# The up products of a fused adapter and feed-forward kernel, five groups behind the first product in place of six

## The chip, the cores and the metric

The kernel runs on one core of a Trainium2 chip. The metric is the device time of one execution in microseconds (us); beside it stands the span of one profiled execution, which is what the trace covers. The engines are called as in the profile: PE (TensorE matmul), PEld (its weight loads), DVE (VectorE), ACT (ScalarE), POOL (GpSimd) and SP (SyncE, which here only issues DMAs).

## What is computed

Every one of 8 batches picks one of 16 weight matrices by its adapter id. The product with that matrix goes through a feed-forward network with 16 heads of 64 channels, whose channels are permuted first and put back at the end, and the input is added. Cut to what matters:

```python
y = einsum('bsi,boi->bso', x, weight[adapter_ids])      # 8 x 256 x 1024, f32
t = y.reshape(2048, 1024)[:, perm].reshape(2048, 16, 64)
t = gelu(einsum('bhd,hdm->bhm', t, up), approximate=False)   # 64 -> 256 per head
t = einsum('bhm,hmd->bhd', t, down)                          # 256 -> 64 per head
out = x + t.reshape(2048, 1024)[:, argsort(perm)].reshape(8, 256, 1024)
```

## The kernel before

**Two streams of work on PE.** The first product runs in 32 units (`lora_unit`, g = 0 to 31), each 256 output columns of one batch; two units make a group, so a batch takes two groups and there are 16 groups (j = 0 to 15). The feed-forward part runs in 32 units of its own (f = 0 to 31), each two heads for 512 tokens. Two of them make a pair, p = 0 to 15: the up product of a pair (`up_unit`, lines 504, 507, 510), then gelu on ACT (`gelu`, line 301), then the down product (`down_unit`, line 525). Eight feed-forward units belong to one chunk of two batches.

**The order is written out by hand.** Each engine has its own program with a loop over the same j. On PE a turn j is: the two first-product units of group j, the up product of pair j - LEAD, the down product of pair j - LEAD - 1. With LEAD = 6 the first up product follows group 6, the first down product follows group 7. The last seven turns (j = 16 to 22) have no first product left, only up and down products. `UP_GROUPS` says in which turns ACT and DVE split the up weights (`up_high`, line 278, `up_low`, line 366), `UP_AFTER` and `DOWN_AFTER` after which weight block SP issues the loads of up and down weights.

**Matmul inputs are split.** The first product and the up product work on a high part (a copy on ACT in a shorter format) and a low part (the rest, a subtraction on DVE): `w_high`/`w_low` (lines 267, 355), `x_high`/`x_low` (273, 360; in odd turns), `t_high`/`t_low` (291, 371).

**The way from the first product to the up product goes through HBM.** DVE sums the two parts of a unit out of PSUM (`y_sum`, line 379), ACT parks the result with a DMA in the HBM tensor `y_rows` (`y_park`, line 284), and POOL gathers permuted rows of it with an indirect DMA (`gather_t`, line 235). The first gather of a chunk waits until all eight units of the chunk are parked. The last unit of chunk c is in group 4c + 3.

**POOL's queue** is one fixed list of indirect DMAs, per pair: two gathers of t, two scatters of finished rows (`scatter`, line 245, after `add_x`, line 385, on DVE), two gathers of rows of x (`gather_rows`, line 241). An instruction that waits holds back all behind it. The gathers of pair 12 (f = 24, 25), the first of the last chunk, wait for the parked block of unit 31; all that stands behind them up to the last scatter (f = 31) comes after that.

**Order within a turn.** On ACT: `x_high`, `t_high` of the pair whose up product is in this turn, `w_high` of unit 2j + 2, `y_park` of both units, `gelu` of the pair, `w_high` of unit 2j + 3. On DVE: `add_x` of the pair whose down product was in the turn before, `w_low` of unit 2j + 1, `x_low`, `t_low`, `y_sum` of unit 2j, `w_low` of unit 2j + 2, in two turns `up_low`, `y_sum` of unit 2j + 1. The four PSUM buffers are shared by both streams. Hence two waits on PE: the second up unit of a pair waits for `y_sum` of the group just before it (line 492), and the first unit of the next group waits for `gelu` of the pair's first unit (line 467).

Of the kernel before, what the change touches and what calls it, by code (L numbers as in the profile page):

```python
# [45 lines left out]

PAIR, LEAD = 2, 6
L_GROUPS = NL // PAIR  # L50
PAIRS = NF // PAIR
GROUPS = PAIRS + LEAD + 1
UP_GROUPS = (4, 5)
UP_HEADS = FU // len(UP_GROUPS)
UP_AFTER, DOWN_AFTER = 7, 9


def build(nc, x_cols, x_rows, w, up, down, perm, ids, out_rows):
# [3 lines left out]
    with ctx:  # L62
# [198 lines left out]
        def _(act):  # L261
# [13 lines left out]
            def up_high(n):  # L275
                f = slice(n * UP_HEADS, (n + 1) * UP_HEADS)
                act.wait_ge(up_in, 16)
                nc.scalar.activation(up_hi[:, f, :], up_raw[:, f, :], ACT.Copy).then_inc(up_hi_done, 1)

            def y_park(g):  # L280
                row = (g // LU) * D + (g % LPB) * OU
                tok = (g // LPB % BC) * S
                act.wait_ge(y_summed, OT * (g + 1))
                act.dma_start(y_rows[row:row + OU, tok:tok + S].rearrange("(o p) s -> p o s", o=OT),
                              y_out[:, g % YS, :, :]).then_inc(y_parked[g % YS], 16)
# [7 lines left out]
            def gelu(f):  # L293
                if f == 0:

                    act.wait_ge(up_lo_done, len(UP_GROUPS))
                if f >= HS:
# [32 lines left out]
            for j in range(GROUPS):  # L330
                if j < L_GROUPS:
# [6 lines left out]
                    y_park(PAIR * j)  # L338
                    if j in UP_GROUPS:
                        up_high(UP_GROUPS.index(j))  # L340
                    y_park(PAIR * j + 1)
# [8 lines left out]
        def _(dve):  # L350
            def w_low(g):
                for n in range(2):
                    k = slice(n * HALF, (n + 1) * HALF)
                    dve.wait_ge(w_hi_done, 2 * (g - PAIR) + n + 1)
                    nc.vector.tensor_tensor(w_lo[:, g % WS, k, :], w_raw[:, g % WRAW, k, :],  # L355
                                            w_hi[:, g % WS, k, :].bitcast(F32), ALU.subtract).then_inc(w_lo_done, 1)
# [6 lines left out]
            def up_low(n):  # L363
                f = slice(n * UP_HEADS, (n + 1) * UP_HEADS)
                dve.wait_ge(up_hi_done, n + 1)
                nc.vector.tensor_tensor(up_lo[:, f, :], up_raw[:, f, :], up_hi[:, f, :].bitcast(F32),
                                        ALU.subtract).then_inc(up_lo_done, 1)
# [6 lines left out]
            def y_sum(g):  # L374
                if g >= YS:
                    dve.wait_ge(y_parked[g % YS], 16 * (g // YS))
                for o in range(OT):
                    dve.wait_ge(lora_done, OT * g + o + 1)
                    nc.vector.tensor_reduce(y_out[:, g % YS, o, :], y_bank(g, o).rearrange("p c s -> p s c"),  # L379
                                            mybir.AxisListType.X, ALU.add).then_inc(y_summed, 1)  # L380
# [29 lines left out]
            for j in range(GROUPS):  # L410
# [3 lines left out]
                if j < L_GROUPS:  # L414
# [7 lines left out]
                    if j + 1 < L_GROUPS:  # L422
                        w_low(PAIR * (j + 1))
                    if j in UP_GROUPS:
                        up_low(UP_GROUPS.index(j))
                    y_sum(PAIR * j + 1)
# [145 lines left out]
```

## Time and profile before

| | us |
|---|---|
| median of 3 runs (302.99 to 303.82) | 303.16 |
| the profiled execution's own time | 303.74 |
| its span in the trace | 301.9 |
| PE busy | 294.5 |
| DVE busy | 177.5 |
| ACT busy | 159.1 |
| POOL busy | 118.5 |

The granted clock of TensorE was 9 or more tenths of full speed in all 40 slices of the span. PE is busy in nearly all of the span, but a matmul's end is modelled and matmuls overlap, so its busy share alone doesn't say that it sets the time; the waits on it do. An engine with a low share can still set the end if the stretch in which it has its work is short.

### The profile page before, as it was taken

What the parts mean: (1) busy time and instruction counts of PE and PEld (TensorE: products, weight loads), DVE (VectorE), ACT (ScalarE), POOL (GpSimd) and SP (SyncE); (2) the same over time, 40 slices, a digit from 0 to 9 for tenths busy, and PEclk for the clock granted to TensorE, in tenths of its full rate; (3) what the DMA queues carried; (4) which work ended last, traced back from release to release, by engine and by line L of the source; (5) the groups of instructions that cost most, each with busy time, mean ns of one, the idle gap of its engine ahead of it and who ended that gap; (6) DMA issues with size and microseconds to landing.
All of it is one profiled execution on the core that took longest, in us unless ns stands there. A gap on an engine that the chain in (4) does not pass through costs nothing. (4 is left out here: it accounts for less than half of the span.)

```text
span 301.9 us, 4314 instructions
## 1 busy us (share of the span) xinstructions
PE 294.5 (98%) x1672; PEld 211.8 (70%) x1672; DVE 177.5 (59%) x210; ACT 159.1 (53%) x179; POOL 118.5 (39%) x104
## 2 busy tenths in 40 slices
PE   8999999999999999999999999999999999999994
PEld 3788888888878758587685867858587685544440
DVE  2778769779765856294753937459283723343332
ACT  4637335346539272763529453392733407777740
POOL 2000000068460037273542604648171504777753
PEclk9999999999999999999999999999999999999999
DMA  5999999999997958869593783968244133566643
GB/s 188 336 424 421 422 419 406 304 334 382 381 390 253 310 185 301 292 232 359 194 352 151 282 278 129 346 234 282 91 150 128 69 106 104 178 196 200 213 156 139
DMA packets 23779, 77.87 MB, mean 258 GB/s; under 512 B 2896, under 2 KB 11472, under 8 KB 18768
## 3 DMA queue, kind: packets, MB, share of 16 engines
q1 hardware_dynamic: 6912, 43.39, 38.9%
q0 software_dynamic: 7712, 25.18, 24.2%
q10 hardware_dynamic: 9136, 9.05, 8.5%
q8 instruction: 13, 0.21, 0.3%
q14 instruction: 6, 0.05, 0.0%
HBM read 60.82 MB, written 16.78 MB: 257 GB/s over the span
## 5 line engine op out<-in xcount | busy, mean ns | idle before, releaser
L476 PE MATMUL ps<-x_pair,w_hi 128*128 128x512 f32 x480 | 171.1, 401 | 0.6 <-issue 0.3
L477 PE MATMUL ps<-x_pair,w_lo 128*128 128x256 f32 x480 | 134.8, 281 | 0.0
L476 PEld LDWEIGHTS ps<-x_pair,w_hi 128*128 128x128 f32 x480 | 90.2, 188 | 29.8 <-issue 7.2
L301 ACT ACTIVATE hidden<-ps 128x1024 f32<-128x1024 f32 x64 | 61.0, 1029 | 65.8 <-PE ps L510 60.1
L267 ACT ACTIVATE w_hi<-w_raw 128x1024 fp32r<-128x1024 f32 x60 | 60.4, 1060 | 59.1 <-PE ps L477 31.7
L477 PEld LDWEIGHTS ps<-x_pair,w_lo 128*128 128x128 f32 x480 | 90.7, 189 | 0.0
L235 POOL DMA_INDIRECT t_raw<-y_rows,idx x32 | 39.3, 1228 | 112.9 <-DMA y_rows<-y_out 100.9
L355 DVE TENSOR_TENSOR w_lo<-w_raw,w_hi 128x1024 fp32r<-128x1024 f32 x60 | 70.7, 1220 | 17.7 <-ACT w_hi L267 17.7
L525 PE MATMUL ps<-hidden,down_sb 128*64 128x512 f32 x256 | 58.2, 598 | 0.0
L245 POOL DMA_INDIRECT out_rows<-rows,idx x32 | 36.8, 1150 | 54.6 <-DVE rows L385 50.4
L379 DVE TENSOR_REDUCE y_out<-ps 128x256 f32<-128x512 f32 x64 | 42.6, 685 | 20.8 <-PE ps L477 20.8
L385 DVE TENSOR_TENSOR rows<-ps,rows 128x512 f32<-128x512 f32 x32 | 21.5, 689 | 48.4 <-PE ps L525 48.4
L241 POOL DMA_INDIRECT rows<-x_rows,idx x32 | 40.4, 1264 | 9.8 <-issue 9.8
L525 PEld LDWEIGHTS ps<-hidden,down_sb 128*64 128x64 f32 x256 | 17.0, 136 | 33.3 <-issue 33.0
L371 DVE TENSOR_TENSOR t_lo<-t_raw,t_hi 128x512 fp32r<-128x512 f32 x32 | 21.2, 688 | 24.5 <-ACT t_hi L291 24.5
L504 PE MATMUL ps<-t_hi,up_hi 64*128 64x512 f32 x128 | 27.3, 420 | 0.6 <-issue 0.6
L507 PE MATMUL ps<-t_lo,up_hi 64*128 64x512 f32 x128 | 25.5, 391 | 0.0
L510 PE MATMUL ps<-t_hi,up_lo 64*128 64x512 f32 x128 | 25.5, 388 | 0.0
L504 PEld LDWEIGHTS ps<-t_hi,up_hi 64*128 64x128 f32 x128 | 12.3, 184 | 10.7 <-issue 7.9
L291 ACT ACTIVATE t_hi<-t_raw 128x512 fp32r<-128x512 f32 x32 | 19.3, 643 | 0.0
L360 DVE TENSOR_TENSOR x_pair<-x_raw,x_pair 128x2048 fp32r<-128x2048 f32 x7 | 16.0, 2290 | 1.6 <-ACT x_pair L273 1.6
L510 PEld LDWEIGHTS ps<-t_hi,up_lo 64*128 64x128 f32 x128 | 12.3, 184 | 2.6
(23 smaller groups left out, 82.8 us busy)
## 6 DMA issues: line engine op xcount, KB each, us to landing
w_raw<-w SPq DMA_DIRECT2D x30, 1024.0 KB, 7.6
y_rows<-y_out ACTq DMA_DIRECT2D x32, 256.0 KB, 6.8
x_raw<-x_cols SPq DMA_DIRECT2D x7, 1024.0 KB, 7.7
w_raw<-w SPq DMA_DIRECT2D x4, 256.0 KB, 5.2
hidden<-up SPq DMA_DIRECT2D x1, 1024.0 KB, 10.0
down_sb<-down SPq DMA_DIRECT2D x1, 1024.0 KB, 10.9
w_raw<-w SPq DMA_DIRECT2D x2, 384.0 KB, 6.9
x_raw<-x_cols ACTq DMA_DIRECT2D x2, 256.0 KB, 3.1
```

What stands on the lines that cost most here:

```text
L235: nc.gpsimd.indirect_dma_start(t_raw[:, f % TG, :], None, y_rows[0:D * (chunk + 1), :], rows_of(f)).then_inc(t_in[f % TG], 16)
L241: nc.gpsimd.indirect_dma_start(rows[:, f % XR, :], None, x_rows, rows_of(f)).then_inc(rows_in[f % XR], 16)
L245: nc.gpsimd.indirect_dma_start(out_rows, rows_of(f), rows[:, f % XR, :], None).then_inc(out_written[f % XR], 16)
L267: nc.scalar.activation(w_hi[:, g % WS, k, :], w_raw[:, g % WRAW, k, :], ACT.Copy).then_inc(w_hi_done, 1)
L301: nc.scalar.activation(hidden[:, f % HS, m, :, :], up_banks(f, m)[:, :, :], ACT.Gelu).then_inc(gelu_done, 1)
L355: nc.vector.tensor_tensor(w_lo[:, g % WS, k, :], w_raw[:, g % WRAW, k, :], w_hi[:, g % WS, k, :].bitcast(F32), ALU.subtract).then_inc(w_lo ...
L379: nc.vector.tensor_reduce(y_out[:, g % YS, o, :], y_bank(g, o).rearrange("p c s -> p s c"), mybir.AxisListType.X, ALU.add).then_inc(y_summ ...
L476: nc.tensor.matmul(acc, w_hi[:, ws, k, col], x_pair[:, xs, k, :, :], start=(k == 0), stop=False)
L477: last = nc.tensor.matmul(acc[:, 0, :], w_lo[:, ws, k, col], x_hi[:, xs, k, :], start=False, stop=(k == KT - 1))
L504: nc.tensor.matmul(acc[:, h, :], up_hi[own, f % FU, col], t_hi[own, ts, :], start=True, stop=False)
L510: last = nc.tensor.matmul(acc[:, h, :], up_lo[own, f % FU, col], t_hi[own, ts, :], start=False, stop=True)
L525: last = nc.tensor.matmul(acc[h * DH:(h + 1) * DH, :], down_sb[:, 2 * (f % FU) + h, m, :], hidden[:, f % HS, m, h, :], start=(m == 0), sto ...
```

## The change

Five numbers change. `LEAD` becomes 5, so every up and down product runs one turn earlier relative to the first product, and the loops have 22 turns in place of 23. Since PSUM buffers are chosen by the turn, each pair keeps the same relation to its neighbours. `UP_GROUPS` becomes (3, 4), and the loads of up and down weights are issued after weight blocks 6 and 8. The number of instructions on each engine stays the same, and so does the order of POOL's queue.

```diff
-PAIR, LEAD = 2, 6
+PAIR, LEAD = 2, 5
 L_GROUPS = NL // PAIR
 PAIRS = NF // PAIR
 GROUPS = PAIRS + LEAD + 1
-UP_GROUPS = (4, 5)
+UP_GROUPS = (3, 4)
 UP_HEADS = FU // len(UP_GROUPS)
-UP_AFTER, DOWN_AFTER = 7, 9
+UP_AFTER, DOWN_AFTER = 6, 8
```

On DVE, in turn 5 (first row: `w_low` of unit 11, then `x_low`; last row: `w_low` of unit 13 in the next turn), - is before and + is after:

```order
 L355 TENSOR_TENSOR w_lo<-w_raw,w_hi 128x1024 x2
 L360 TENSOR_TENSOR x_pair<-x_raw,x_pair 128x8x256
+L371 TENSOR_TENSOR t_lo<-t_raw,t_hi 128x512 x2
 L379 TENSOR_REDUCE y_out<-ps 128x256 x2
 L355 TENSOR_TENSOR w_lo<-w_raw,w_hi 128x1024 x2
-L366 TENSOR_TENSOR up_lo<-hidden,up_hi 128x1024
 L379 TENSOR_REDUCE y_out<-ps 128x256 x2
 L355 TENSOR_TENSOR w_lo<-w_raw,w_hi 128x1024 x2
```

The two `t_low` of pair 0 now stand ahead of `y_sum` of unit 10, and `up_low` has left the turn.

On ACT, the same turn 5 (second row: `x_high` of batch 3):

```order
 L267 ACTIVATE w_hi<-w_raw 128x1024 x2
 L273 ACTIVATE x_pair<-x_raw 128x8x256
+L291 ACTIVATE t_hi<-t_raw 128x512 x2
 L267 ACTIVATE w_hi<-w_raw 128x1024 x2
-L284 DMA y_rows<-y_out 128x2x256
-L278 ACTIVATE up_hi<-hidden 128x1024
-L284 DMA y_rows<-y_out 128x2x256
+L284 DMA y_rows<-y_out 128x2x256 x2
+L301 ACTIVATE hidden<-ps 128x1024 x4
 L267 ACTIVATE w_hi<-w_raw 128x1024 x2
```

The gelu of pair 0 comes one turn earlier, behind the parking of unit 11, and the first `t_high` comes before `w_high` of unit 12.

On DVE at the end of the program, where only adds and `t_low` are left:

```order
 L385 TENSOR_TENSOR rows<-ps,rows 128x512 x2
 L371 TENSOR_TENSOR t_lo<-t_raw,t_hi 128x512 x2
-L385 TENSOR_TENSOR rows<-ps,rows 128x512 x2
-L371 TENSOR_TENSOR t_lo<-t_raw,t_hi 128x512 x2
 L385 TENSOR_TENSOR rows<-ps,rows 128x512 x6
 L62 UNCONDITIONAL_BRANCH
```

One pair fewer is left behind the last group of the first product: five pairs in place of six.

## Rows read from the trace of the kernel before

**Rows 1.** The page's engines: busy us, share of the span, instructions.

```profile
PE 294.5 (98%) x1672; PEld 211.8 (70%) x1672; DVE 177.5 (59%) x210; ACT 159.1 (53%) x179; POOL 118.5 (39%) x104
```

**Rows 2.** Timeline of PE, groups 1 to 7: start, length, instruction, idle before it.

```profile
19.48 0.50 PE L476 MATMUL ps<-x_pair,w_hi 128*128 128x512 f32 x1 [0.28 <-DVE w_lo L355]
...
87.58 0.50 PE L504 MATMUL ps<-t_hi,up_hi 64*128 64x512 f32 x2
...
90.92 0.47 PE L476 MATMUL ps<-x_pair,w_hi 128*128 128x512 f32 x1 [0.31 <-issue]
...
102.38 0.50 PE L504 MATMUL ps<-t_hi,up_hi 64*128 64x512 f32 x2
...
106.22 0.65 PE L525 MATMUL ps<-hidden,down_sb 128*64 128x512 f32 x2
```

**Rows 3.** Timeline of PE from the end of group 15 on.

```profile
247.74 0.50 PE L504 MATMUL ps<-t_hi,up_hi 64*128 64x512 f32 x2
...
261.04 0.50 PE L504 MATMUL ps<-t_hi,up_hi 64*128 64x512 f32 x2
...
264.02 0.65 PE L525 MATMUL ps<-hidden,down_sb 128*64 128x512 f32 x2
...
267.60 0.50 PE L504 MATMUL ps<-t_hi,up_hi 64*128 64x512 f32 x2
```

**Rows 4.** All waits, by engine and line: us in total, times, longest.

```profile
ACT w_hi L267 <- DMA w_raw<-w: 1.6, 1, 1.6
```

**Rows 5.** Timeline of DVE, turn 5 and the end of turn 6.

```profile
73.52 2.41 DVE L355 TENSOR_TENSOR w_lo<-w_raw,w_hi 128x1024 fp32r<-128x1024 f32 x2
75.86 1.21 DVE L366 TENSOR_TENSOR up_lo<-hidden,up_hi 128x1024 fp32r<-128x1024 f32 x1
77.00 1.27 DVE L379 TENSOR_REDUCE y_out<-ps 128x256 f32<-128x512 f32 x2
...
87.69 0.69 DVE L379 TENSOR_REDUCE y_out<-ps 128x256 f32<-128x512 f32 x1 [0.19 <-PE ps L477]
```

**Rows 6.** Timeline of ACT: parking of unit 7, first copy of t, first gelus.

```profile
54.50 0.37 ACTq L284 DMA_DIRECT2D y_rows<-y_out  x1
...
80.69 0.61 ACT L291 ACTIVATE t_hi<-t_raw 128x512 fp32r<-128x512 f32 x1
...
88.88 3.77 ACT L301 ACTIVATE hidden<-ps 128x1024 f32<-128x1024 f32 x4 [4.77 <-PE ps L510]
```

**Rows 7.** Timeline of POOL: the first two gathers of t.

```profile
62.11 1.76 POOL L235 DMA_INDIRECT t_raw<-y_rows,idx  x1 [56.48 <-DMA y_rows<-y_out]
64.18 0.96 POOL L235 DMA_INDIRECT t_raw<-y_rows,idx  x1 [0.30 <-issue]
```

**Rows 8.** DMA issues, us to landing: second gather, a late gather; parked blocks.

```profile
t_raw<-y_rows,idx POOLq DMA_INDIRECT x1, 7.7
...
t_raw<-y_rows,idx POOLq DMA_INDIRECT x1, 3.5
...
DMA to landing us min/median/max: 2.2/6.6/13.9
```

**Rows 9.** Timeline of POOL, with one row of DVE, behind the first product's end.

```profile
251.57 1.46 POOL L235 DMA_INDIRECT t_raw<-y_rows,idx  x1 [9.45 <-DMA y_rows<-y_out]
...
255.44 1.00 POOL L245 DMA_INDIRECT out_rows<-rows,idx  x1 [1.15 <-DVE rows L385]
...
257.86 0.69 DVE L371 TENSOR_TENSOR t_lo<-t_raw,t_hi 128x512 fp32r<-128x512 f32 x1 [2.10 <-ACT t_hi L291]
258.04 1.37 POOL L241 DMA_INDIRECT rows<-x_rows,idx  x1 [0.30 <-issue]
...
276.91 0.95 POOL L235 DMA_INDIRECT t_raw<-y_rows,idx  x1 [0.30 <-issue]
...
293.31 0.97 POOL L245 DMA_INDIRECT out_rows<-rows,idx  x1 [2.27 <-DVE rows L385]
...
298.46 0.97 POOL L245 DMA_INDIRECT out_rows<-rows,idx  x1 [0.75 <-DVE rows L385]
```

## The prediction

> **What bounds the kernel now.** I read four things in this order: the engines, the timeline of PE, what surrounds each of its waits on DVE, ACT and POOL, and POOL's queue at the end.
>
> PE is busy in 98% of the span [rows 1]. That it also sets the time shows in the regularity of its row. Six groups of the first product take 87.58 - 19.48 = 68.1 us [rows 2], 11.35 each, with nothing between. At the end, where no first product is left, a pair of up and down products takes 267.60 - 261.04 = 6.56 us, of it 264.02 - 261.04 = 2.98 for the up product [rows 3]. PE really waits in two places only, at the first two up products: they take 90.92 - 87.58 = 3.34 and 106.22 - 102.38 = 3.84 us against 2.98 [rows 2], so 0.36 and 0.86 are waits, 1.22 together.
>
> All work on PE stays, and none is done faster. A shift of LEAD can therefore gain at most about these 1.22 us, and otherwise only open new waits or push another engine past PE at the end. The second is where to look: POOL. Its gathers for the last chunk can't start before the last block of the first product is parked, at 251.57 [rows 9], 3.83 us after the first product's end at 247.74 [rows 3]. From there its queue runs without a wait worth naming until 291.04 (293.31 less the 2.27 of waiting) [rows 9]. Only then does POOL wait for PE again, 2.27 us before scatter 28 and 0.75 before the last one [rows 9]. So POOL, at 39% of the span, has about three us to spare in the last 50.
>
> **The change part by part.**
>
> *The end, on PE.* One up and one down product more now lie ahead of the end of group 15, so that end moves from 247.74 to 247.74 + 6.56 = 254.30, and five pairs in place of six come behind it. PE's own end doesn't move by this: a pair costs the same on either side. Value zero.
>
> *The end, on POOL.* The gate of POOL's last run moves with group 15: 251.57 + 6.56 = 258.13. What stands behind it is unchanged, 33 indirect DMAs up to the last scatter. Before, the first 29 took 291.04 - 251.57 = 39.47 us. One wait in there goes: scatter 16 waited 1.15 in place of the usual gap of 0.30 [rows 9], since its add came late; now pair 8 is done a turn earlier. That leaves 39.47 - 0.85 = 38.62. Then come 0.30 and the last four scatters, whose adds will be there, at 1.00 + 0.30 each [rows 9]. The last starts at 258.13 + 38.62 + 0.30 + 3 x 1.30 = 300.95, against 298.46 [rows 9]: **+2.5 us**. POOL has become the engine that ends last, and the path from the last scatter to the end of the span (301.9 - 298.46 = 3.44) stays as it is.
>
> Bounds: if the wait of scatter 16 stays in another form, +3.35. If no instruction of POOL were drawn out, the 8 gathers of t, 16 scatters and 9 gathers of x left would step by 0.95 to 1.00 plus 0.30 [rows 9], about 41 us from first to last start in place of 42.8: +0.7. I take +2.5, since the same instructions ran in the same order beside the same DVE work.
>
> Why some are drawn out is visible: a gather of x at 258.04 took 1.37 us, and DVE ran a subtraction of t with both operands in SBUF from 257.86 to 258.55 [rows 9]; the gather ended at 259.41, 0.86 behind the subtraction, not much less than a whole undisturbed length of 0.97. The Trainium skill, page "SBUF — State Buffer", section "Who interferes with whom", says that a two-input VectorE instruction contends with GpSimd's reads of SBUF but, as an inference, not with the making of DMA descriptors. By that, the subtraction isn't what stretches the gather; if nothing stretched it, the end would cost the 0.7 of the lower bound in place of 2.5. The row speaks against the rule here.
>
> *The end, PE held by late gathers.* The gather of f = 30 stood at 276.91 [rows 9], and its up product three pairs after 267.60 [rows 3], at 287.28: 10.4 us between. Now the gather comes 6.56 - 0.85 = 5.7 later and the up product doesn't, so 4.7 are left for landing, 3.5 [rows 8], copy, 0.61 [rows 6], and subtraction, 0.69 [rows 9]: 4.8. So PE may be held there, by about one us once the second unit and the gelus between are counted, and by up to 4.3 if a landing took the 7.7 of the busy stretch [rows 8]. The one us is hidden: without it, the last scatter's add would be ready 2.5 us before POOL reaches it.
>
> *The first pair.* The up product of pair 0 now follows group 5, at 76.2 (19.48 + 5 x 11.35), and its data have one group less. Step by step: splitting half of the up weights in turn 3 puts 1.21 us [rows 5] ahead of `y_sum` of unit 7, so the parking at 54.50 [rows 6] and the first gather at 62.11 move by about 1.2, the second gather from 64.18 [rows 7] to 65.4. It lands 7.7 later [rows 8], at 73.1; copy 0.61 and subtraction 0.69 make 74.4. On DVE, `y_sum` of unit 10 (1.27), `w_low` of unit 12 (2.41) and `y_sum` of unit 11 (1.27) [rows 5] are queued behind that subtraction: 79.3. For that last sum wait the second up unit on PE (a PSUM buffer) and, on ACT, the parking of unit 11, behind which the first gelu is queued; the next group on PE waits for the gelu. In the trace this tail took from 88.38 (87.69 + 0.69) [rows 5] to 90.92 [rows 2], 2.54, gelu at 88.88 [rows 6] included. So group 6 starts at 81.8, where 76.2 + 2.98 = 79.2 would have been free of waits: 2.6 us. The two waits of before, 1.22, go: the second up product now stands before a down product, which covers gelu, and in an even turn without `x_low`. Net **+1.4 us**.
>
> Bounds: if t is there in time, DVE sets it. Turn 5 then swaps `up_low`, 1.21, for two subtractions of t, 0.69 each, so the sum of unit 11 ends near the 78.3 (77.00 + 1.27) of before [rows 5], group 6 at 80.8: net +0.4. Upwards, a parked block took 6.6 in the median and 13.9 at most [rows 8]; one two us later than before makes the net +3.4.
>
> *Loads.* Up and down weights are issued one weight block earlier on SP's queue, about 1 MB each ahead of blocks 7 and 9. Cover: ACT waited for a weight block once, 1.6 us, in the whole span [rows 4], elsewhere for sums or PE. I take zero; without the cover, the same 1.6 once.
>
> *Chunks 1 and 2.* Between the last block of a chunk and its first up product there is still one whole group with a pair before and after it, over 30 us. Zero.
>
> **Sum.** +1.4 at the first pair moves everything behind it, POOL's gate too, and +2.5 comes on top: +3.9. The profiled execution would take 303.74 + 3.9 = 307.6 with a span of about 305.8. It lay 0.58 above the median of the runs, so against the median: 303.16 + 3.9 = 307.06, rounded to 307.0.
>
> **The rivals.**
> - *Only one of the two costs, or both at their low bounds.* The first pair at +0.4 and the end at +2.5 make 306.1; 1.4 and 0.7 make 305.3; 0.4 and 0.7 make 304.3. For it: DVE's own order, not the gather, may be the later in turn 5 by a small margin. Against it: the landing of 7.7 is a row of the same stretch.
> - *Late data hold PE as well.* A parked block or a gather two us later than in the rows gives the first pair +3.4, and a lasting wait at scatter 16 the end +3.35: 303.16 + 6.75 = 309.9. For it: landings reach 13.9 [rows 8]. Against: the queue is emptier at 56 us, once both weight loads are over.
> - *POOL keeps pace (no slower than before).* If under pressure every instruction of POOL took the shortest gather's 0.95 + 0.30, the last start would be 3.83 + 32 x 1.25 = 43.8 us behind the end of group 15, where the unchanged last start, 298.46 - 254.30 = 44.2, needs no more: nothing lost at the end. The first gathers too would be issued 0.8 sooner (0.95 in place of 1.76 [rows 7]), and the first pair falls to about +0.5: 303.7. It decides from a mean step of 1.26 us down. Against: no scatter is shorter than 0.97, and the mean step of before was 38.62 / 29 = 1.33. The rule quoted above is the same rival by another reason, with the chance that I give here.
> - *The waits of before go and nothing comes*: 303.16 - 1.2 = 301.9. It would need the sum of unit 11 ended by 77.7, before DVE can have it.
>
> **How the numbers follow.** Forecast with both costs near their value, 305.6 to 308.4: 0.56. Low bounds, 304.1 to 305.6: 0.16. Late data, above 308.4: 0.17. POOL keeps pace, 303.7: 0.08. Faster: 0.03. The range takes in the low bounds from 304.2 and late data up to 309.4; it leaves out the last two cases and the far end of late data. About 0.3%, 0.9 us, is what a measurement of this kernel can tell from no change. So faster 0.03, same 0.08, slower 0.89.
>
> **What would show it.** In the trace after: group 6 starting near 81.8 with PE idle inside the first up product, the second one without idle time; POOL's gather of the last chunk near 259.5 and no wait before scatters 28 to 31; DVE's last add done some two us before the last scatter starts. It is wrong if POOL waits for DVE before its last scatters as before, or if the first pair runs without a wait on PE.

## The result, and the profile after

The changed kernel took 307.20 us in the median of 10 runs (304.98 to 309.45), the kernel before on the same occasions 303.72 (302.99 to 304.74): 3.5 us or 1.1% slower, ratio 1.0112 with a 95% interval of 1.0074 to 1.0151. The forecast was 307.0, in a range of 304.2 to 309.4. The profiled execution took 307.33 with a span of 305.5, 3.6 more than before. Its runs also spread over 4.5 us, where those of before spread over 1.8.

PE does the same work; its share falls because the span grows (compare [rows 1]):

```profile
PE 295.2 (97%) x1672; PEld 211.5 (69%) x1672; DVE 177.0 (58%) x210; ACT 159.3 (52%) x179; POOL 110.7 (36%) x104
```

**At the first pair.** The timeline of PE after, to be read beside [rows 2]:

```profile
76.17 0.50 PE L504 MATMUL ps<-t_hi,up_hi 64*128 64x512 f32 x2
...
78.31 0.50 PE L504 MATMUL ps<-t_hi,up_hi 64*128 64x512 f32 x2 [0.48 <-DVE y_out L379]
...
80.86 0.47 PE L476 MATMUL ps<-x_pair,w_hi 128*128 128x512 f32 x1 [0.89 <-ACT hidden L301]
...
92.13 0.50 PE L504 MATMUL ps<-t_hi,up_hi 64*128 64x512 f32 x2
...
95.09 3.65 PE L525 MATMUL ps<-hidden,down_sb 128*64 128x512 f32 x16
```

The first up product takes 80.86 - 76.17 = 4.69 us, the second 95.09 - 92.13 = 2.96, in place of 3.34 and 3.84. Together they cost 0.47 more than before. Both waits carry the names that the prediction gave them, the sum on DVE and then gelu on ACT. What set them shows on DVE in turn 5 (beside [rows 5]), on ACT, where t arrives, and on POOL (beside [rows 7]):

```profile
70.01 2.29 DVE L360 TENSOR_TENSOR x_pair<-x_raw,x_pair 128x2048 fp32r<-128x2048 f32 x1 [0.40 <-ACT x_pair L273]
72.22 1.28 DVE L371 TENSOR_TENSOR t_lo<-t_raw,t_hi 128x512 fp32r<-128x512 f32 x2
73.42 1.28 DVE L379 TENSOR_REDUCE y_out<-ps 128x256 f32<-128x512 f32 x2
74.62 2.35 DVE L355 TENSOR_TENSOR w_lo<-w_raw,w_hi 128x1024 fp32r<-128x1024 f32 x2
76.89 1.28 DVE L379 TENSOR_REDUCE y_out<-ps 128x256 f32<-128x512 f32 x2
```

```profile
55.52 0.37 ACTq L284 DMA_DIRECT2D y_rows<-y_out  x1
...
71.08 1.38 ACT L291 ACTIVATE t_hi<-t_raw 128x512 fp32r<-128x512 f32 x2 [1.11 <-DMA t_raw<-y_rows,idx]
```

```profile
61.96 1.88 POOL L235 DMA_INDIRECT t_raw<-y_rows,idx  x1 [55.77 <-DMA y_rows<-y_out]
64.15 0.96 POOL L235 DMA_INDIRECT t_raw<-y_rows,idx  x1 [0.30 <-issue]
```

DVE has no gap from 70.01 to the end of the sum at 78.17: the data were there when it came to them, though by a small margin. The second copy of t ended at 72.46 (71.08 + 1.38), and the subtraction that needs it began some 0.4 us later. Unit 7 was parked 1.0 us later (55.52 against 54.50), but the gather followed it sooner, so the first gather started at 61.96, no later than the 62.11 of before.

**At the end.** POOL behind the gate, beside [rows 9]:

```profile
258.49 1.47 POOL L235 DMA_INDIRECT t_raw<-y_rows,idx  x1 [27.53 <-DMA y_rows<-y_out]
...
282.30 0.95 POOL L235 DMA_INDIRECT t_raw<-y_rows,idx  x1 [0.31 <-issue]
...
295.13 0.97 POOL L245 DMA_INDIRECT out_rows<-rows,idx  x1 [0.31 <-issue]
296.90 0.97 POOL L245 DMA_INDIRECT out_rows<-rows,idx  x1 [0.80 <-DVE rows L385]
...
302.05 0.97 POOL L245 DMA_INDIRECT out_rows<-rows,idx  x1 [0.75 <-DVE rows L385]
```

The gate is where it was expected, 3.83 us behind the end of group 15 at 254.66. But POOL waits again before its last four scatters, 0.5 us longer than its usual gap before the first of them. It is PE that ends last, and PE has been held. The waits on PE in the last two pairs, the ACT and DVE rows that release them, and the landing of the gather of unit 30:

```profile
281.05 0.50 PE L504 MATMUL ps<-t_hi,up_hi 64*128 64x512 f32 x2
...
283.20 0.50 PE L504 MATMUL ps<-t_hi,up_hi 64*128 64x512 f32 x2 [0.48 <-issue]
...
284.78 3.65 PE L525 MATMUL ps<-hidden,down_sb 128*64 128x512 f32 x16
...
288.98 0.50 PE L504 MATMUL ps<-t_hi,up_hi 64*128 64x512 f32 x2 [0.55 <-ACT hidden L301]
...
292.30 0.50 PE L504 MATMUL ps<-t_hi,up_hi 64*128 64x512 f32 x2 [1.51 <-issue]
...
293.88 6.66 PE L525 MATMUL ps<-hidden,down_sb 128*64 128x512 f32 x30
```

```profile
278.20 0.63 ACT L291 ACTIVATE t_hi<-t_raw 128x512 fp32r<-128x512 f32 x1 [0.69 <-DMA t_raw<-y_rows,idx]
...
287.30 0.63 ACT L291 ACTIVATE t_hi<-t_raw 128x512 fp32r<-128x512 f32 x1 [3.23 <-DMA t_raw<-y_rows,idx]
287.83 1.92 ACT L301 ACTIVATE hidden<-ps 128x1024 f32<-128x1024 f32 x2
289.64 0.63 ACT L291 ACTIVATE t_hi<-t_raw 128x512 fp32r<-128x512 f32 x1
```

```profile
281.81 1.28 DVE L385 TENSOR_TENSOR rows<-ps,rows 128x512 f32<-128x512 f32 x2
...
287.96 0.69 DVE L371 TENSOR_TENSOR t_lo<-t_raw,t_hi 128x512 fp32r<-128x512 f32 x1 [4.87 <-ACT t_hi L291]
290.30 0.69 DVE L371 TENSOR_TENSOR t_lo<-t_raw,t_hi 128x512 fp32r<-128x512 f32 x1 [1.65 <-ACT t_hi L291]
290.91 1.28 DVE L385 TENSOR_TENSOR rows<-ps,rows 128x512 f32<-128x512 f32 x2
```

```profile
t_raw<-y_rows,idx POOLq DMA_INDIRECT x1, 5.0
```

Pair 14's up product takes 284.78 - 281.05 = 3.73 in place of 2.98. The down product behind it and the wait after it take 288.98 - 284.78 = 4.20 in place of 3.58, and pair 15's up product 293.88 - 288.98 = 4.90. That is 0.75 + 0.62 + 1.92 = 3.3 us of waiting. ACT stands 3.23 us for the gather of unit 30, which was issued at 282.30 and landed 5.0 us later. At 283.20 and 292.30 the profile names no releaser ("issue"). The program has the second up unit of a pair wait there for two adds on DVE, which stand behind the pair's second subtraction of t, and they end 0.1 us before it starts: at 283.09 for units 24 and 25 (281.81 + 1.28), at 292.19 for units 26 and 27 (290.91 + 1.28). With 0.47 at the first pair this makes 3.8, less 0.1 by which PE's first group began earlier, and the last scatter starts 302.05 - 298.46 = 3.6 later.

### The profile page after: what moved, and what is told of

Same layout as the page of the kernel before. It is cut to its first block and busy times, and to the rows that moved or that the text cites. A ratio compares the mean times of both kernels' runs of the same rounds, so it can differ in the third digit from the quotient of the medians.

```text
span 305.5 us, 4316 instructions
## 1 busy us (share of the span) xinstructions
PE 295.2 (97%) x1672; PEld 211.5 (69%) x1672; DVE 177.0 (58%) x210; ACT 159.3 (52%) x179; POOL 110.7 (36%) x104
## 5 line engine op out<-in xcount | busy, mean ns | idle before, releaser
L235 POOL DMA_INDIRECT t_raw<-y_rows,idx x32 | 34.3, 1071 | 156.0 <-DMA y_rows<-y_out 147.5
L245 POOL DMA_INDIRECT out_rows<-rows,idx x32 | 38.3, 1196 | 22.3 <-DVE rows L385 15.6
L241 POOL DMA_INDIRECT rows<-x_rows,idx x32 | 36.2, 1131 | 9.7 <-issue 9.7
```

The source lines that it names most:

```text
L235: nc.gpsimd.indirect_dma_start(t_raw[:, f % TG, :], None, y_rows[0:D * (chunk + 1), :], rows_of(f)).then_inc(t_in[f % TG], 16)
L241: nc.gpsimd.indirect_dma_start(rows[:, f % XR, :], None, x_rows, rows_of(f)).then_inc(rows_in[f % XR], 16)
L245: nc.gpsimd.indirect_dma_start(out_rows, rows_of(f), rows[:, f % XR, :], None).then_inc(out_written[f % XR], 16)
```

## The experiments

Two readings of the end had to be told apart: gathers that come too late behind POOL's gate and hold PE, or POOL's run as such. For the first pair: DVE's queue, or the arrival of t.

**1. Four DMAs out of the run behind the gate.** The changed kernel, POOL's loop:

```diff
+                late = p > -2 and (2 * p + 4) % FU == 0
-                for f in (2 * p + 4, 2 * p + 5):
+                for f in () if late else (2 * p + 4, 2 * p + 5):
                     if f < NF:
                         gather_t(f)
 ...
+                for f in (2 * p + 4, 2 * p + 5) if late else ():
+                    if f < NF:
+                        gather_t(f)
```

> The changed kernel, with one edit in POOL's queue: in the turns in which the gathers of t wait for a new chunk (pairs 4, 8 and 12), the two scatters and the two gathers of x stand ahead of those gathers. So four indirect DMAs leave the run behind the last gate and use the time in which POOL waits. Theory (the loss at the end is that the gathers of pairs 14 and 15 come too late behind the gate, and PE waits for them): the gathers of pair 15 are issued some 5 us earlier than 282.3, ACT waits for none of them, the tail's pairs on PE take 6.6 us each, PE ends near 297.7 in place of 301.0, and the time falls by 3 us, to about 304.2. Rival (those gathers land late because of traffic on the DMA engines, whatever POOL's queue does): pair 15 is held nearly as before, under 1 us gained. What is left against the kernel before is then the wait at the first pair, 0.5 us.

Measured: 303.87 us (10 runs, 303.38 to 305.08) against 303.37 before, ratio 1.0022 (1.0005 to 1.0039). The waits of ACT for a gather of t shrink to one:

```profile
ACT t_hi L295 <- DMA t_raw<-y_rows,idx: 0.2, 1, 0.2
```

Before its last four scatters POOL waits 2.31 and three times 0.75 us, as in the kernel before. The loss at the end is gone, and the spread of the runs with it (1.7 us); the 0.5 left is the first pair's. So the end's whole loss hangs on what stands behind the gate.

**2. The same DMAs, gathers of t first.** The changed kernel:

```diff
+                early = {10: (24, 25, 26, 27), 11: (28, 29), 12: (30, 31), 13: ()}
-                for f in (2 * p + 4, 2 * p + 5):
+                for f in early.get(p, (2 * p + 4, 2 * p + 5)):
```

> The changed kernel, with the gathers of t of the last chunk moved ahead among themselves: units 24 to 27 directly behind the gate, 28 and 29 a round later, 30 and 31 one round earlier than now; the number of indirect DMAs behind the gate stays. It separates POOL's total run from the place of its gathers of t. Theory (late gathers hold PE): PE is held no more, but POOL's 33 DMAs now end last; by their lengths in the changed kernel (37.6 us for the first 29, then 0.3 and three steps of 1.3) the last scatter starts at about 300.3 in place of 302.05: 1.7 us gained, with no wait of POOL before the last scatters. Rival (POOL's total run alone sets the end): no change, within 0.3 us.

Measured: 305.50 us (4 runs, 305.16 to 306.01) against 303.37, ratio 1.0064 (1.0040 to 1.0089). The last four pairs' up products on PE take 2.95 to 3.00 us. POOL now ends last, with no wait before its last scatters:

```profile
299.46 0.97 POOL L245 DMA_INDIRECT out_rows<-rows,idx  x1 [0.30 <-issue]
300.73 0.97 POOL L245 DMA_INDIRECT out_rows<-rows,idx  x1 [0.30 <-issue]
```

This is the run that the prediction had put at the end, and it is worth 305.50 - 303.87 = 1.6 us against the first experiment. The change itself lost that much and, through late gathers, 1.7 more (307.20 - 305.50; the two stem from different occasions, so the split is good to some tenths).

**3. The adds between the two subtractions.** The changed kernel, DVE in the last two turns with t:

```diff
                     for f in down_of(j - 1):
                         add_x(f)
+                    if j == PAIRS - 1 + LEAD:
+                        t_low(NF - 1)
 ...
                     for f in up_of(j):
-                        t_low(f + PAIR)
+                        if f + PAIR < NF - 1:
+                            t_low(f + PAIR)
```

> The changed kernel, with one edit on DVE near the end: the adds of units 26 and 27 stand between the two subtractions of t of the last pair, not behind both. Theory: the late gather of the last pair costs PE more than its own lateness, since the two adds are queued behind the second subtraction and free the PSUM buffer that the second up unit of the pair needs; in the changed kernel that unit started at 292.30, right behind the adds' end at 292.19. With the edit the adds end near 289.9 and the unit starts near 291.1: 1.2 us gained at the end. Rival (the second unit waits for its own t, or for gelu): no gain, within 0.3 us.

PE and DVE at the last pair:

```profile
290.69 0.50 PE L507 MATMUL ps<-t_hi,up_hi 64*128 64x512 f32 x2 [0.86 <-ACT hidden L301]
...
292.76 0.50 PE L507 MATMUL ps<-t_hi,up_hi 64*128 64x512 f32 x2 [0.28 <-DVE t_lo L371]
```

```profile
290.27 1.28 DVE L385 TENSOR_TENSOR rows<-ps,rows 128x512 f32<-128x512 f32 x2
292.01 0.69 DVE L371 TENSOR_TENSOR t_lo<-t_raw,t_hi 128x512 fp32r<-128x512 f32 x1 [0.45 <-ACT t_hi L291]
```

The second unit follows the first by 2.07 us in place of 3.32, and waits for its own t now: 1.25 us less, as expected. The time, 306.56 (5 runs, 304.86 to 307.80), is 0.6 below the changed kernel's, within both spreads. The profiled run lost part of the gain to a gather of unit 30 that landed in 5.5 us, and its first group began 1.0 us later than in the changed kernel (20.34 against 19.37). POOL's queue also stands close behind: there it no longer waits before scatters 28 and 29. The chain is shown in the trace; that it lowers the time is not.

**4. The sum of unit 11 ahead of weight block 12.** The changed kernel, DVE in turn 5:

```diff
                     y_sum(PAIR * j)
+                    if j == LEAD:
+                        y_sum(PAIR * j + 1)
                     if j + 1 < L_GROUPS:
                         w_low(PAIR * (j + 1))
                     if j in UP_GROUPS:
                         up_low(UP_GROUPS.index(j))
-                    y_sum(PAIR * j + 1)
+                    if j != LEAD:
+                        y_sum(PAIR * j + 1)
```

> The changed kernel, with one edit on DVE in turn 5: the sum of unit 11 stands ahead of the low part of weight block 12, not behind it. Theory (DVE's queue in turn 5 sets the wait at the first pair, not the arrival of t): the sum of unit 11 ends near 77.0 in place of 78.2, the first gelu starts near 77.5, and group 6 starts near 79.5 in place of 80.9: 1.3 us gained, all of it at the first pair, the end unchanged. Rival (t arrives too late, so DVE's order doesn't matter): group 6 stays at 80.9. A loss is possible if the low part of block 12, now ending near 79.3, comes late for group 6.

PE at the start of group 6:

```profile
79.61 0.47 PE L479 MATMUL ps<-x_pair,w_hi 128*128 128x512 f32 x1 [0.47 <-ACT hidden L301]
```

The first up product, from 76.11, takes 3.50 in place of 4.69, so DVE's order set it. But the time is 307.29 (4 runs, 306.88 to 311.13): no gain. In the profiled run 0.8 of the 1.2 us came back at the end, where the last pairs were held that much more (the wait ahead of pair 15 reached 1.28) behind a gather that landed in 5.8 us; and the runs differ by more than that anyway. Alone, this run doesn't settle what the first pair is worth in time; the next does.

**5. Both edits, 1 and 4.**

> The changed kernel with two edits together: in POOL's queue the scatters and the gathers of x stand ahead of the gathers of t that wait for a new chunk, and on DVE, in turn 5, the sum of unit 11 stands ahead of the low part of weight block 12. Theory (late gathers at the end and DVE's order at the first pair are all that the shift to five groups costs): the end is as in the kernel before, the first up product takes 3.5 us in place of 4.7, and the kernel before loses 1.2 us at its first two up products, so this one comes out 0.7 us faster than before, near 302.7 where before has 303.4. Rival (the shift costs something that the two edits don't touch): no faster than the first edit alone, 0.5 us slower than before.

Measured: 302.52 us (12 runs, 301.31 to 303.88) against 303.34 (35 runs), ratio 0.9974 (0.9948 to 0.9999). It is 0.8 us faster than the kernel before, near the 0.7 expected, and 1.35 below experiment 1. So the first pair's 1.2 us does reach the end once PE is free there. The gain over the kernel before is small, and its interval ends just below one.

**6. The same edit of POOL's queue in the kernel before.** The diff of experiment 1 on LEAD = 6.

> The kernel before (LEAD = 6) with the edit in POOL's queue alone: scatters and gathers of x ahead of the gathers of t that wait for a new chunk. Theory (in the kernel before PE sets the end and POOL has a few us to spare): no change, within 0.3 us, though the last gathers of t come earlier or later by some us. Rival (POOL's queue already costs something in the kernel before): faster by up to 1 us.

Measured: 305.18 us (10 runs, 304.13 to 306.38) against 303.34, ratio 1.0056 (1.0030 to 1.0082): 1.8 us slower, which neither theory had said. POOL and ACT show why:

```profile
254.32 1.01 POOL L245 DMA_INDIRECT out_rows<-rows,idx  x1 [13.31 <-DVE rows L389]
...
259.87 0.95 POOL L235 DMA_INDIRECT t_raw<-y_rows,idx  x1 [0.30 <-issue]
```

```profile
265.06 0.63 ACT L295 ACTIVATE t_hi<-t_raw 128x512 fp32r<-128x512 f32 x1 [2.12 <-DMA t_raw<-y_rows,idx]
```

With LEAD = 6 the adds of units 16 and 17 come only after group 15, so the scatters that now stand first hold the gather of unit 24 back to 259.87, against 251.57 before. ACT waits 2.12 us for it, and pair 12's up product on PE takes 4.90, as pair 15's did in the changed kernel. What the expectation missed is that the same two scatters are ready before the gate with five groups and behind it with six. The run is a second witness for the mechanism: late gathers of t, made by other means, cost PE the same way, here at a pair in the middle of the tail.

**7. The weights' part alone.** The kernel before with UP_GROUPS = (3, 4), UP_AFTER, DOWN_AFTER = 6, 8.

> The kernel before (LEAD = 6) with one part of the change alone: the loads of up and down weights one weight block earlier each, and their split in turns 3 and 4 in place of 4 and 5. Theory (this part costs nothing, since no engine waits for a weight block there): same time as before, within 0.3 us; PE shows the two waits at the first two up products as before, 0.4 and 0.9 us. Rival (the loads crowd out weight blocks, or the split delays the first parked blocks): PE waits in groups 1 to 6, or the first up product is later by up to 1.2 us.

Measured: 303.22 us (10 runs) against 303.34, ratio 0.9991 (0.9968 to 1.0015), the first up products at 3.34 and 3.86. This part of the change costs nothing.

**8. The shift in the other direction.** LEAD = 7, UP_GROUPS = (5, 6), UP_AFTER, DOWN_AFTER = 8, 10.

> The kernel before with the shift in the other direction: LEAD = 7, the split in turns 5 and 6, the loads after weight blocks 8 and 10. Theory (PE sets the end unless a gather of t is late, and the work on PE doesn't depend on LEAD): POOL's gate for the last chunk comes 6.6 us earlier, near 245, six more us of room at the end, and no gain from it; the time stays within 0.5 us of before, the difference being what the first two up products wait (turns 7 and 8; 1.2 us before). Rival (a shorter way behind the first product is what counts, so each step of LEAD moves the end): slower by some us.

Measured: 303.47 us (10 runs) against 303.34, ratio 1.0000 (0.9974 to 1.0027). PE's first two up products:

```profile
101.03 0.50 PE L504 MATMUL ps<-t_hi,up_hi 64*128 64x512 f32 x2 [0.83 <-DVE y_out L379]
103.57 0.47 PE L476 MATMUL ps<-x_pair,w_hi 128*128 128x512 f32 x1 [0.89 <-ACT hidden L301]
```

The first takes 103.57 - 98.54 = 5.03 here, the second 2.96: again an odd turn, in which `x_low` lies on DVE, and again the same two waits. More room at the end brings nothing; in these runs the number of groups between the two products matters through these waits, through late gathers and, with five groups, through POOL's run behind its gate.

## Why the prediction was right, and where it was not

**What bounds the kernel: right.** PE's work didn't change, no pair got faster, and the loss is waits on PE. Experiment 8 shows the same from the other side.

**The first pair: mechanism right, size off.** The forecast was +1.4, the measurement +0.47, which is the lower bound given (+0.4, DVE alone). The term that was mis-sized is the arrival of t. The prediction moved the first gather by the 1.2 us by which the parking moved and kept the 7.6 us between the two. The gather followed the parking by 6.4 us, so it stayed at 61.96 and the data were there when DVE came to them. Why it followed sooner, no run shows; with the 0.4 us of margin seen above, that DVE came last was a near thing. The second wait of before went as predicted: 2.96 at the second up product. That DVE's order sets this place is shown by experiments 4 and 5.

**The end: right gate, wrong engine last.** The step that failed is "the one us is hidden". The prediction put POOL's run last, at +2.5, and PE's hold at one us beneath it. In the changed kernel it is the other way about: PE is held 3.3 us and ends last, and POOL would have reached its scatter 28 only 0.5 us earlier. By the prediction's own sign its account of the end is wrong, since POOL waits for DVE before its last scatters again (0.80 and three times 0.75). Three things made the hold larger than one us:
- The gather of unit 30 landed in 5.0 us, not 3.5. A packet of the instruction queue was under way at the time (last section). This one size decides which engine ends last: with 3.5 the hold would have been some 1.5 us shorter, and POOL, 0.5 us from its scatter 28, would have ended last as forecast. That is an estimate from these rows; no run moved that packet.
- Pair 14 was held already, by 0.75, which the prediction didn't reckon: ACT stood 0.69 us for the gather of unit 28, though that landed in 3.5.
- The adds of units 26 and 27 are queued on DVE behind the second subtraction of t, and the second up unit waits for the buffer that they free. The prediction counted the second unit and gelu, not DVE's queue. In experiment 3's trace this is worth 1.25 us.

POOL's run, on the other hand, was shorter than reckoned. Its first 29 instructions took 295.13 + 0.97 - 258.49 = 37.6 us in place of 38.6, as only two in place of six were drawn out (took longer than usual) by a subtraction on DVE. Alone it costs 1.6 us (experiment 2 against 1).

So the end cost about 3.1 us in place of 2.5, the first pair 0.5 in place of 1.4, and the sum of 3.5 is close to the 3.9 by luck, since the two errors have opposite signs. That 307.20 lies even closer to 307.0 is luck as well: the forecast was counted from a median of 303.16, and beside the change the kernel before took 303.72. Both parts of the end's loss, POOL's run and PE's hold, stem from one cause that the prediction had named, POOL's gate 6.6 us nearer to the end.

**The rivals.** Of "late data hold PE as well" only the name fits. Neither of its conditions came: the first pair's t wasn't late, and scatter 16 followed with the usual gap of 0.30. PE was held by the gather of unit 30, which stands in the prediction's own step with a bound of 4.3. "Both at their low bounds" holds for the first pair alone. "POOL keeps pace" fell: the run is the bound in experiment 2. "The waits of before go and nothing comes" fell too: the first pair waits 1.7 us (4.69 - 2.98). The Trainium skill, page "SBUF — State Buffer", section "Who interferes with whom", infers that a two-input VectorE instruction doesn't hold up the making of DMA descriptors; the rows of the last section again speak against it (2.27 and 1.96 us where 0.95 is common).

**Loads, chunks 1 and 2: zero, as forecast.** Experiment 7 shows it for the loads. For the chunks, PE's pairs 4 and 8 show no wait in the trace after.

## What to carry to other kernels

An engine at 40% of the span can have no room at all in the stretch behind its last gate: count the instructions in its queue from that gate to the end and set their sum against what is left of the bounding engine's work. When such a queue comes to lie near the bound, look first at which entries feed the bounding engine and which only drain results, and move the draining ones that are ready before the gate ahead of it; whether they are ready depends on the pipeline's depth, as experiments 1 and 6 show with one edit and opposite results. When data come late, follow the wait through every in-order queue that they pass, since a late subtraction also delays the adds queued behind it.

## What the runs showed of the hardware

**A POOL DMA issue waits for DVE's subtraction.** In the kernel before, 42 of the 96 gathers and scatters start while DVE is subtracting with both operands in SBUF. Of these, 41 end 0.82 to 0.96 us after that subtraction; the exception, at 73.55, started 0.03 us after its subtraction did and took 0.96. The 54 others took 0.95 to 1.01 us each. The subtraction of x from 70.12 to 72.41 and that of a weight block from 73.52 to 75.93 (two instructions) went with POOL instructions that ended at 73.24 (70.97 + 2.27) and 76.77 (74.81 + 1.96), 0.83 and 0.84 behind. Those are lengths of 2.27 and 1.96 us. The rows, from DVE and from POOL of the kernel before:

```profile
70.12 2.29 DVE L360 TENSOR_TENSOR x_pair<-x_raw,x_pair 128x2048 fp32r<-128x2048 f32 x1 [0.40 <-ACT x_pair L273]
```

```profile
70.97 2.27 POOL L241 DMA_INDIRECT rows<-x_rows,idx  x1 [0.31 <-issue]
...
74.81 1.96 POOL L235 DMA_INDIRECT t_raw<-y_rows,idx  x1 [0.31 <-issue]
```

It looks like a hold until DVE is through, then a fresh issue. No run took the subtraction away, so it is a regularity of the rows, not a tested cause.

**Gathers land late beside a packet of the instruction queue.** In the changed kernel the gather of unit 30 landed in 5.0 us, and in experiments 3 and 4 in 5.5 and 5.8; that of unit 31 behind it took 4.4 to 5.2. In experiments 1 and 2 it was the gather of unit 27, in 5.1 and 4.8, and in experiment 6 that of unit 24, in 5.2. Most others of the stretch took 3.4 to 3.9. What the late ones share is a packet of 16 KB on a DMA queue that the profile calls instruction. In the changed kernel it began at 284.92, between the issue of unit 30's gather at 282.30 and its landing. The queue's line between 284.75 and 285.20 (packets, MB, share):

```profile
q8 instruction: 1, 0.02, 13.4%
```

In experiment 1 it began at 264.59, in the flight of unit 27's gather, whose t PE didn't need at once. Over the ten traces (the two kernels and the eight experiments), 80 gathers of t were issued after 250 us. In 52 of them no such packet began within 4 us of the issue, and these landed in 3.4 to 3.9 us; all that took longer than 4.0 are among the other 28, though some of those were not late. So the coincidence is shown; that the packet holds the gather up is not, since no run moved it. Where such a gather feeds PE directly, it may be part of the wide spread of the runs, which fell from 4.5 us to 1.7 in experiment 1.
